# An out projection as plain float32 matmuls in an eight-core transformer and state-space kernel

## The chip, the cores and the metric

The kernel runs as one program on the 8 cores of one Trainium2 chip. The metric is the device time of the slowest core, in microseconds (us), as the median over runs. In the texts TensorE is also PE (PEld is its weight load), VectorE is DVE, ScalarE is ACT, GpSimd is POOL, and SyncE (SP) issues the DMAs.

## What is computed

The input is 2 batches of 2048 tokens with 256 features, in float32. Four blocks follow each other, each with a residual and a layer norm: a channel attention (softmax over a 256 x 256 matrix), an MLP of width 2048 with 4-bit weights, a state-space block of the Mamba-2 kind, and an MLP of width 1024 of which two of every four hidden values are kept. The change is at the end of the third block:

```python
    y = y.reshape(b, L, D_INNER)                    # D_INNER = 512, four heads of 128
    g = y * jax.nn.silu(z)
    y = g * lax.rsqrt(jnp.mean(g * g, axis=-1, keepdims=True) + EPS) * norm_w
    return y @ W_out.T                              # W_out: 256 x 512
```

## The kernel before

Each batch belongs to four cores, and each core owns the last 512 of the 2048 tokens in an order of its own. A core goes through all tokens in five chunks of 4, 4, 4, 2 and 2 tiles of 128 (`TILES`), since the state of the scan must come from the tokens ahead. Only the last two chunks, the "own" ones, `a` = 3 and `b` = 4, yield outputs. `HT` is 2, the tiles of an own chunk.

Nearly all products are taken as three matmuls of reduced float32 (`float32r`), by `exact3`: each operand is split into a high part (a rounded copy) and a low part (the operand less its high part), and the terms high by low, low by high and high by high are added in PSUM. They stand in the profile at lines L70, L71 and L72. A few small products and y_rows are plain float32 matmuls. No engine has a scheduler: the order of each engine's instructions is written out by hand in one block for an engine, and semaphores (`c_...`) order them against each other.

Where the out projection stands in these orders:

- Set-up, in the last blocks of chunk 0: ScalarE scales the 4 heads' weights by the norm weights in place (`ssm_out_scaled`, L813) and copies them to the high part `wo_h` (`ssm_out_hi`); GpSimd makes the low part `wo_l` in two halves (L574) and then `skip_i`, which counts up `c_wch` to 8.
- `gate_rows` (VectorE, L1460) makes the gated rows of a tile, `g_transpose` (TensorE, L2082) transposes them into PSUM, `g_hi` (ScalarE) copies them to `gt_h`, `g_lo` (VectorE, a `lo_part` at L1186) makes `gt_l`, and `out_proj` (TensorE) multiplies: for each of two tiles and four heads three matmuls with 128 x 128 weights and 256 columns moving. `square` (ScalarE, L984) and `inv_rms` (GpSimd, L694 and L696) make the inverse root, and `add_out` (VectorE, L1472) adds the product times it to the rows.
- After `add_out` come the third layer norm (`ln3`, GpSimd's power, `ln3_apply` L1484) and `x3_transpose` (L2105), which feeds the last MLP.

TensorE's order around it, for `a`: `g_transpose(a, 0)`, `g_transpose(a, 1)`, `x2_transpose(b)` (L1885), `out_proj(a, 0)`, `dt_proj(b)` (L1913), `in_proj(b, 4)`, `(b, 0)`, `(b, 1)`, `out_proj(a, 1)`, `in_proj(b, 2)`, `z_proj(b, 0)`, `in_proj(b, 3)`, `decay_sums(b)` (L1944, L1952), `segment_sums(b, 0)` (L2037), `decay_rows(b, 0)`, `segment_sums(b, 1)`. For `b`: `y_rows(b, 1)` (L2069, L2075), `g_transpose(b, 0)`, `g_transpose(b, 1)`, `gate_and_up(0, 1)`, `out_proj(b, 0)`, `out_proj(b, 1)`, `gate_and_up(0, 2)`, `(0, 3)`, `(1, 0)`, `x3_transpose(1)`.

VectorE's order around it, for `a`: `ln2_apply(b)`, `g_lo(a, 0)`, `x2_lo_own(b)`, `new_state(a, 1)`, `g_lo(a, 1)`, `dt_bias_added(b)` (L1341), `dt_one_plus(b)`, `dt_inverse(b)` (L1356, it waits for `um`, GpSimd L601), the convolutions `conv(b, 4)`, `(b, 0)`, `(b, 1)`, `(b, 2)` (L1330). For `b`: `gate_rows(b, 1)`, `g_lo(b, 0)`, `g_lo(b, 1)`, `gated1(0, 1)` (L1496), `mlp1_low_down`, `add_out(b, 0)`, `add_out(b, 1)`, `ln3(b)`. GpSimd's, for `a`: two `mlp1_low` (L701), `inv_rms(a, 1)`, `dt_ratio(b)`.

Of the kernel before, what the change touches and what calls it, by code (L numbers as in the profile page):

```python
# [14 lines left out]
P = 128  # L15
# [59 lines left out]
def build(nc, x_in, xt_in, keep_in, codes, scales, w_in, conv_w, conv_b, dt_bias, a_log, d_skip, norm_w, w_out, w_mlp1, out):  # L75
    ctx = ExitStack()
    with ctx:
# [162 lines left out]

        win_h = sb("win_h", [P, KT, D_IN + HEADS], F32R)
        win_l = sb("win_l", [P, KT, D_IN], F32R)
        wo_h = sb("wo_h", [P, HEADS, H], F32R)
        wo_l = sb("wo_l", [P, HEADS, H], F32R)
        soft_wt = sb("soft_wt", [P, 2, KT * H], F32R)

        rows_at = cursor[0]
# [46 lines left out]
        for i in range(REGIONS):  # L294
# [4 lines left out]
        zs, ee, au_h, au_l, cs, gg = over(  # L299
            region_at[0], ("zs", [P, HT, D_INNER], F32), ("ee", [P, HT, HEADS, P], F32), ("au_h", [P, HT, HEADS, P], F32R),  # L300
            ("au_l", [P, HT, HEADS, P], F32R), ("cs", [P, HT, HEADS, P], F32), ("gg", [P, HT, D_INNER], F32))
        gt_h, gt_l = over(xt_at, ("gt_h", [P, HT, HEADS, P], F32R), ("gt_l", [P, HT, HEADS, P], F32R))
        w1_h, w1_l, w1_raw = [], [], []
        for mb in range(MB):
            h_, l_ = over(region_at[1 + mb], (f"w1_h{mb}", [P, W1_HALF], F32R), (f"w1_l{mb}", [P, W1_HALF], F32R))
# [103 lines left out]
        c_ss = sem("g_square_sum")  # L409
        c_rr = sem("g_inv_rms")  # L410
        c_gT = sem("g_transposed")
        c_gth = sem("gt_hi_ready")
        c_gtl = sem("gt_lo_ready")
        c_o = sem("projected_out")
        c_y3 = sem("y3_ready")
        c_ln3 = sem("ln3_stats")
# [93 lines left out]
        def _(pool):  # L510
# [54 lines left out]
            def ssm_weights_low():  # L565
                for k in range(KT):
                    pool.wait_ge(c_wah, k + 1)
                    pool.tensor_tensor(win_l[:, k], win_raw[:, k], win_h[:, k, 0:D_IN].bitcast(F32), ALU.subtract).then_inc(c_wch, 1)
                pool.tensor_tensor(win_h[:, :, D_IN:], win_raw[:, :, DT_COLS], win_h[:, :, DT_COLS].bitcast(F32),
                                   ALU.subtract).then_inc(c_wch, 1)  # L570
                pool.wait_ge(c_wah, KT + 1)
                for half in range(2):
                    heads = slice(half * HEADS // 2, (half + 1) * HEADS // 2)
                    pool.tensor_tensor(wo_l[:, heads], wo_raw[:, heads], wo_h[:, heads].bitcast(F32), ALU.subtract).then_inc(c_wch, 1)  # L574
                pool.tensor_tensor(skip_i[:], ident.unsqueeze(1).broadcast_to([P, HEADS, P]),
                                   d4[:].unsqueeze(2).broadcast_to([P, HEADS, P]), ALU.mult).then_inc(c_wch, 1)

# [215 lines left out]
        def _(act):  # L793
# [16 lines left out]
            def ssm_out_scaled():  # L810
                act.wait_ge(c_nw, 1)
                for k in range(HEADS):
                    act.activation(wo_raw[:, k], wo_raw[:, k], ACT.Identity, scale=nw[:, k:k + 1]).then_inc(c_wcs, 1)  # L813

            def ssm_out_hi():
                act.wait_ge(c_wcs, HEADS)
                copy(wo_h[:], wo_raw[:]).then_inc(c_wah, 1)

            def xs_hi_first():
                act.wait_ge(s_x_first, 16)  # L820
# [117 lines left out]
            def x_tok(c, t):  # L938
                act.wait_ge(c_tr, TB[c] + t + 1)
                if c + t == 0:  # L940
                    act.wait_ge(c_wch, 8)
                if c > 0:

                    act.wait_ge(c_ds, TB[c])
                if c > PRE:
                    act.wait_ge(c_y, HT * own(c))
                if c > PRE:
                    copy(xtk[:, t].rearrange("p h d -> p (h d)"), tr_ps(c, t)[:]).then_inc(c_xtk, 1)
                else:
                    act.activation(xtk[:, t].rearrange("p h d -> p (h d)"), tr_ps(c, t)[:], ACT.Tanh).then_inc(c_xt, 1)  # L950
# [32 lines left out]
                    act.wait_ge(c_ss, u)  # L983
                act.activation(squares, gg[:, t], ACT.Square, accum_out=ss[:, t:t + 1]).then_inc(c_ss, 1)  # L984

            def g_hi(c, t):
                u = HT * own(c) + t
                act.wait_ge(c_gT, u + 1)
                if u >= HT:
                    act.wait_ge(c_o, u - HT + 1)  # L990
                copy(gt_h[:, t].rearrange("p h t -> p (h t)"), gt_ps[t][:]).then_inc(c_gth, 1)

            def mlp1_high(mb, third):
                cols = slice(third * W1_HALF // 3, (third + 1) * W1_HALF // 3)
# [41 lines left out]
            for c in range(CHUNKS):  # L1036
                p, q = c - 1, c - 2
                for n in range(NB0):
                    gelu(c, n)
                    if c == 0 and n - 1 in DEQUANT_AT:  # L1040
                        weights_hi(DEQUANT_AT[n - 1])
                    if c > 0 and n == 6 + late(p):
                        dt_exp(p)
                    if c + 1 < CHUNKS and n == NB0 - 1:
                        for k in range(KT):
                            at_hi(c + 1, k)
                    h_hi(c, n)
                    if c == 0 and n == 0:
                        weights_hi(3)
                    if c == 0 and n in (12, 13):  # L1050
                        ssm_in_hi(n - 12)
                    if c == 0 and n == 14:
                        ssm_out_scaled()
                    if c == 0 and n == 15:
                        ssm_out_hi()
                    if c + 1 < CHUNKS and n == 3:
                        xt_hi(c + 1)
                    if c > 1 and n == 0:
                        x_tok(q, 2)
                        x_tok(q, 3)  # L1060
                    if c > 0 and n == 4 + late(p):
                        if p < PRE:
                            for k in range(KT):
                                x2_hi(p, k)
                        else:
                            x2_hi_own(p)
                    if c > 0 and n == 6 + late(p):
                        dt_ln(p)
                    if c > 0 and p < PRE:
                        if 5 <= n - late(p) < 5 + XB:  # L1070
                            xbc_in(p, BLOCK_ORDER[n - late(p) - 5])
                        if n == 9 + late(p):
                            decay_sum_in(p)
                        if n == 10 + late(p):
                            conv_tanh(p)
                        if n == 12 + 2 * late(p):
                            x_tok(p, 0)
                        if n == 14 + late(p):
                            x_tok(p, 1)
                    if p == PRE:  # L1080
                        if n == 5:
                            xbc_in(p, 4)
                        if n == 6:
                            xbc_in(p, 0)
                        if n == 7:
                            xbc_in(p, 1)
                        if n == 8:
                            xbc_in(p, 2)
                            xbc_in(p, 3)
                        if n == 10:  # L1090
                            conv_tanh(p)
                            z_silu(p, 0)
                            z_silu(p, 1)
                        if n == 12:
                            decays(p)
                            for t in range(HT):
                                segment_exp(p, t)
                                rows_exp(p, t)
                        if n == 13:
                            x_tok(p, 0)  # L1100
                        if n == 14:
                            x_tok(p, 1)
# [3 lines left out]
            mlp1_high(0, 0)  # L1106
            mlp1_high(0, 1)
            square(a, 0)
            g_hi(a, 0)
            g_hi(a, 1)  # L1110
            x2_hi_own(b)
            square(a, 1)
            dt_exp(b)
# [19 lines left out]
            mlp1_high(1, 1)  # L1133
            mlp1_high(1, 2)
            silu1(0, 0)
            g_hi(b, 0)
            g_hi(b, 1)
            square(b, 0)
            square(b, 1)
            silu1(0, 1)  # L1140
# [43 lines left out]
        def _(dve):  # L1184
# [274 lines left out]
                    dve.wait_ge(c_ss, u - HT + 1)  # L1459
                dve.scalar_tensor_tensor(gg[:, t], y_ps[t][:], 1.0 if c > PRE else 0.5, zs[:, t], ALU.mult, ALU.mult).then_inc(c_g, 1)  # L1460

            def g_lo(c, t):
                dve.wait_ge(c_gth, HT * own(c) + t + 1)
                lo_part(gt_l[:, t].rearrange("p h t -> p (h t)"), gt_ps[t][:],
                        gt_h[:, t].rearrange("p h t -> p (h t)")).then_inc(c_gtl, 1)

            def add_out(c, t):
                u = HT * own(c) + t

# [223 lines left out]
            ln2_stats(b)  # L1693
            gate_rows(a, 1)
            ln2_apply(b)
            g_lo(a, 0)
            x2_lo_own(b)
            new_state(a, 1)
            g_lo(a, 1)
            dt_bias_added(b)  # L1700
            dt_one_plus(b)
            dt_inverse(b)
# [18 lines left out]
            gated1(0, 0)  # L1721
            gate_rows(b, 0)
            gate_rows(b, 1)
            g_lo(b, 0)
            g_lo(b, 1)
            gated1(0, 1)
            mlp1_low_down()
            add_out(b, 0)
# [60 lines left out]
        def _(pe):  # L1789
# [232 lines left out]
            def z_proj(c, t):  # L2022
# [2 lines left out]
                if c == PRE:  # L2025
                    pe.wait_ge(c_cv, TAPS * (XB * c + t + 2))
                else:
                    pe.wait_ge(c_gtl, HT * own(c - 1) + t + 1)
                tok_proj(z_ps[t][:], c, t, slice(0, D_INNER)).then_inc(c_zp, 1)

            def segment_sums(c, t):
# [51 lines left out]
                mm.then_inc(c_gT, 1)  # L2083

            def out_proj(c, t):
                pe.wait_ge(c_wch, 8)
                pe.wait_ge(c_gtl, HT * own(c) + t + 1)
                if c > PRE:

                    pe.wait_ge(c_gm, HT * (own(c) + 1))  # L2090
                    pe.wait_ge(c_bw, TB[c] + 1)
                for h in range(HEADS):
                    mm = exact3(pe, out_ps(c, t), gt_h[:, t, h], gt_l[:, t, h], wo_h[:, h], wo_l[:, h],
                                start=h == 0, stop=h == HEADS - 1)
                mm.then_inc(c_o, 1)


            def x3_transpose(o):
                c = PRE + o
                pe.wait_ge(c_x3, HT * (o + 1))  # L2100

                pe.wait_ge(*((c_ec, HT + 2), (c_gtl, HT + 1))[o])
                for k in range(KT):
                    for t in range(HT):
                        mm = pe.transpose(x3t_ps(o)[:, k * HALF + t * P:k * HALF + (t + 1) * P], rows[c % 2][:, t, k * P:(k + 1) * P], ident)  # L2105
# [23 lines left out]
            def down1(unit, r):  # L2129
# [11 lines left out]
                if mb == 0 and r == 0:  # L2141
# [1 line left out]
                    if o == 0:  # L2143
                        pe.wait_ge(c_e, HT + 1)
                    else:
                        pe.wait_ge(c_gtl, HT * 2)
                at = 2 * RANK * KT * P + r * H
                for t in range(HT):
                    tok = slice(t * P, (t + 1) * P)
# [202 lines left out]
```

## Time and profile before

| | us |
|---|---|
| median of 3 runs | 486.98 (486.18 to 487.18) |
| the profiled execution, its time | 487.5 |
| its span on the slowest core (core 1) | 485.7 |
| spans of the eight cores | 483.5 to 485.7 |
| PE busy / PEld busy | 442.7 / 398.5 |
| DVE / ACT / POOL busy | 331.8 / 204.5 / 136.9 |

The profile is one execution, taken on the slowest core. The span runs from its first instruction to its last; its time also has what lies around that. Matmuls overlap in the pipeline, so the busy time of PE counts the time in which at least one is under way.

### The profile page before, as it was taken

How to read it: one execution, taken by the hardware profiler on the slowest of the kernel's cores; microseconds unless marked ns; L12 is line 12 of the kernel's file. 1: busy time of each engine (PE TensorE's matmuls, PEld its weight loads, DVE VectorE, ACT ScalarE, POOL GpSimd, SP SyncE). 2: the span in 40 equal slices, each digit the busy share in tenths (PEclk: the TensorE clock that was granted, in tenths of full speed). 3: DMA queues.
4: the chain of work that ended last, by engine and by line, in shares of the span. 5: the costliest groups of instructions: out<-in, count | busy, mean ns of one | idle time of the engine just before them, and what ended most of it. 6: DMA issues, size and time to landing. Idle time of an engine off the chain costs nothing.

```text
span 485.7 us, 7714 instructions; the slowest of 8 cores (483.5 to 485.7 us)
## 1 busy us (share of the span) xinstructions
PE 442.7 (91%) x2900; PEld 398.5 (82%) x2900; DVE 331.8 (68%) x706; ACT 204.5 (42%) x406; POOL 136.9 (28%) x203
## 2 busy tenths in 40 slices
PE   5649799999999999999999999999989989699963
PEld 4647688898888888888888899999989978489953
DVE  2786998964647646555664666686658577968995
ACT  3324344545245332423633334644334645654430
POOL 2242420035411120051103006130304236672532
PEclk9966899999999999999999999999979989999996
DMA  8356212110000000000000000000002510000001
GB/s 232 115 139 177 87 45 88 43 45 1 1 0 1 1 0 23 1 1 1 1 1 0 23 2 0 1 1 2 1 1 68 140 54 2 0 2 2 0 1 43
DMA packets 8276, 16.37 MB, mean 34 GB/s; under 512 B 1712, under 2 KB 2736, under 8 KB 8112
## 3 DMA queue, kind: packets, MB, share of 16 engines
q1 hardware_dynamic: 8240, 15.89, 11.5%
q8 instruction: 23, 0.38, 0.3%
q14 instruction: 13, 0.11, 0.1%
HBM read 15.36 MB, written 0.52 MB: 33 GB/s over the span
## 4 chain that ended last, share of the span: by engine, by line
PE 77%; DVE 13%; issue 4%; ACT 2%; DMA 1%; POOL 1%; DVEq 0%; SPq 0%; POOLq 0%; ACTq 0%; PEldq 0%
PE bank L70 23%; PE bank L71 22%; PE bank L72 22%; DVE mag L1195 2%; PE bank L1913 2%; DVE beats L1506 1%; DMA xall<-in_x 1%; PE bank L2014 1%; DVE dab L1532 1%; PE bank L1994 1%; PE bank L2075 1%; PE bank L1838 1%; PE bank L2069 1%; DVE wf L1206 1%; DVE ee L1443 1%
## 5 line engine op out<-in xcount | busy, mean ns | idle before, releaser
L70 PE MATMUL bank<-at_l,w_h 128*128 128x512 f32 (+1 forms) x320 | 113.6, 355 | 0.7 <-DVE at_l L1186 0.7
L71 PE MATMUL bank<-at_h,w_l 128*128 128x512 f32 (+1 forms) x320 | 113.2, 354 | 0.0
L72 PE MATMUL bank<-at_h,w_h 128*128 128x512 f32 (+1 forms) x320 | 112.6, 352 | 0.0
L1290 DVE TENSOR_TENSOR hb<-hb,bank 128x512 f32<-128x512 f32 (+1 forms) x80 | 46.4, 580 | 65.4 <-PE bank L72 51.2
L858 ACT ACTIVATE hb<-bank 128x512 f32<-128x512 f32 (+1 forms) x80 | 40.9, 511 | 99.2 <-PE bank L72 99.2
L70 PE MATMUL bank<-w_l,hh 128*128 128x256 f32 x256 | 75.9, 297 | 6.1 <-DVE hl L1186 6.1
L795 ACT ACTIVATE hh<-hb 128x512 fp32r<-128x512 f32 (+1 forms) x80 | 43.7, 546 | 78.7 <-DVE hb L1290 78.6
L72 PE MATMUL bank<-w_h,hh 128*128 128x256 f32 x256 | 73.0, 285 | 0.0
L71 PE MATMUL bank<-w_h,hl 128*128 128x256 f32 x256 | 73.0, 285 | 0.0
L1186 DVE TENSOR_TENSOR hl<-hb,hh 128x512 fp32r<-128x512 f32 (+1 forms) x80 | 47.8, 598 | 34.6 <-ACT hh L795 34.3
L72 PEld LDWEIGHTS bank<-at_h,w_h 128*128 128x128 f32 x320 | 62.1, 194 | 8.1
L70 PEld LDWEIGHTS bank<-at_l,w_h 128*128 128x128 f32 x320 | 62.2, 194 | 7.7 <-issue 1.0
L71 PEld LDWEIGHTS bank<-at_h,w_l 128*128 128x128 f32 x320 | 62.3, 195 | 5.9
L70 PEld LDWEIGHTS bank<-w_l,hh 128*128 128x128 f32 x256 | 49.4, 193 | 10.6 <-DVE hl L1186 7.6
L71 PEld LDWEIGHTS bank<-w_h,hl 128*128 128x128 f32 x256 | 49.6, 194 | 1.5
L72 PEld LDWEIGHTS bank<-w_h,hh 128*128 128x128 f32 x256 | 49.5, 193 | 0.0
L1330 DVE SCALAR_TENSOR_TENSOR xc<-bank,cw,xc 128x509 f32<-128x509 f32 (+5 forms) x60 | 38.5, 642 | 2.0
L795 ACT ACTIVATE w_h<-wf 128x512 fp32r<-128x512 f32 x24 | 14.7, 630 | 25.7 <-DVE wf L1206 25.7
L638 POOL TENSOR_TENSOR ewt<-base_e,decay_sum 128x24 f32<-128x24 f32 x3 | 12.6, 4193 | 39.7 <-ACT decay_sum L795 39.7
L543 POOL TENSOR_TENSOR veb<-mvb,eps 128x2 f32<-128x2 f32 (+1 forms) x7 | 1.4, 196 | 73.5 <-DVE mvb L1270 73.5
L543 POOL TENSOR_TENSOR ve<-mv,eps 128x2 f32<-128x2 f32 (+1 forms) x7 | 1.7, 248 | 71.4 <-DVE mv L1270 71.4
L537 POOL TENSOR_TENSOR w_l<-wf,w_h 128x512 fp32r<-128x512 f32 x8 | 10.9, 1383 | 30.9 <-ACT w_h L795 30.9
(251 smaller groups left out, 935.5 us busy)
## 6 DMA issues: line engine op xcount, KB each, us to landing
wq<-in_codes SPq DMA_DIRECT2D x12, 256.0 KB, 2.7
sc<-in_scales SPq DMA_DIRECT2D x12, 256.0 KB, 3.0
w_raw<-in_w_mlp SPq DMA_DIRECT2D x6, 512.0 KB, 7.0
xall<-in_x SPq DMA_DIRECT2D x3, 512.0 KB, 8.1
xt_raw<-in_xt SPq DMA_DIRECT2D x3, 512.0 KB, 11.2
win_raw<-in_w_in SPq DMA_DIRECT2D x1, 1156.0 KB, 8.2
xall<-in_x SPq DMA_DIRECT2D x2, 256.0 KB, 3.1
wo_raw<-in_w_out SPq DMA_DIRECT2D x1, 512.0 KB, 9.8
```

Of the source, the lines that this page charges most:

```text
L70: pe.matmul(out, w_hi, m_lo, start=start, stop=False, **kw)
L71: pe.matmul(out, w_lo, m_hi, start=False, stop=False, **kw)
L72: return pe.matmul(out, w_hi, m_hi, start=False, stop=stop, **kw)
L537: pool.tensor_tensor(w0_l[r][:, i, nib], wf[:, nib], w0_h[r][:, i, nib].bitcast(F32), ALU.subtract).then_inc(s_wlo, 1)
L638: pool.tensor_tensor(ewt[:, c % 2, w], base_e[:, w], decay_sum[:, w], ALU.pow).then_inc(c_ea, 1)
L795: return act.activation(dst, src, ACT.Copy)
L858: act.activation(hb[:, n % 2, 0:TOK[c]], gate_ps(c, n), ACT.Gelu_apprx_tanh).then_inc(s_gelu, 1)
L1186: return dve.tensor_tensor(dst, src, hi.bitcast(F32), ALU.subtract)
L1195: dve.tensor_scalar(mag[:, nib], wq[:, u], 28 - 4 * nib, 6, ALU.logical_shift_left, ALU.arith_shift_right).then_inc(s_deq, 1)
L1290: dve.tensor_tensor(hb[:, n % 2, 0:TOK[c]], hb[:, n % 2, 0:TOK[c]], up_ps(c, n), ALU.mult).then_inc(s_h, 1)
L1330: dve.scalar_tensor_tensor(sums[:, late:], xbc_ps(c, j)[:, 0:n - late], cw[:, j, tap:tap + 1], sums[:, late:], ALU.mult, ALU.add).then_inc ...
L1913: mm = pe.matmul(to, x, w, start=k == 0 and m == 0, stop=k == KT - 1 and m == 1, skip_group_check=True)
```

## The change

The out projection of the own chunks is computed with plain float32 matmuls instead of three reduced ones. The scaled weights go to one float32 tile `wo`, and the transposed gated rows to one float32 tile `gt`. The high and low parts of both, with the instructions that made them, are gone: `ssm_out_hi` on ScalarE, two subtractions on GpSimd and four `g_lo` on VectorE. What waited for a low part of the rows (`c_gtl`) waits for the copy (`c_gtc`), and `out_proj` waits for the scaling (`c_wcs`). The orders of the engines are otherwise kept.

```diff
-        wo_h = sb("wo_h", [P, HEADS, H], F32R)
-        wo_l = sb("wo_l", [P, HEADS, H], F32R)
+        wo = sb("wo", [P, HEADS, H], F32)
...
-        gt_h, gt_l = over(xt_at, ("gt_h", [P, HT, HEADS, P], F32R), ("gt_l", [P, HT, HEADS, P], F32R))
+        gt, = over(xt_at, ("gt", [P, HT, HEADS, P], F32))
...
-                pool.wait_ge(c_wah, KT + 1)
-                for half in range(2):
-                    heads = slice(half * HEADS // 2, (half + 1) * HEADS // 2)
-                    pool.tensor_tensor(wo_l[:, heads], wo_raw[:, heads], wo_h[:, heads].bitcast(F32), ALU.subtract).then_inc(c_wch, 1)
...
-                    act.activation(wo_raw[:, k], wo_raw[:, k], ACT.Identity, scale=nw[:, k:k + 1]).then_inc(c_wcs, 1)
-
-            def ssm_out_hi():
-                act.wait_ge(c_wcs, HEADS)
-                copy(wo_h[:], wo_raw[:]).then_inc(c_wah, 1)
+                    act.activation(wo[:, k], wo_raw[:, k], ACT.Identity, scale=nw[:, k:k + 1]).then_inc(c_wcs, 1)
...
             def x_tok(c, t):
                 act.wait_ge(c_tr, TB[c] + t + 1)
                 if c + t == 0:
-                    act.wait_ge(c_wch, 8)
+                    act.wait_ge(c_wch, 6)
...
-            def g_hi(c, t):
+            def g_copy(c, t):
                 u = HT * own(c) + t
                 act.wait_ge(c_gT, u + 1)
                 if u >= HT:
                     act.wait_ge(c_o, u - HT + 1)
-                copy(gt_h[:, t].rearrange("p h t -> p (h t)"), gt_ps[t][:]).then_inc(c_gth, 1)
+                copy(gt[:, t].rearrange("p h t -> p (h t)"), gt_ps[t][:]).then_inc(c_gtc, 1)
...
-            def g_lo(c, t):
-                dve.wait_ge(c_gth, HT * own(c) + t + 1)
-                lo_part(gt_l[:, t].rearrange("p h t -> p (h t)"), gt_ps[t][:],
-                        gt_h[:, t].rearrange("p h t -> p (h t)")).then_inc(c_gtl, 1)
...
             def out_proj(c, t):
-                pe.wait_ge(c_wch, 8)
-                pe.wait_ge(c_gtl, HT * own(c) + t + 1)
+                pe.wait_ge(c_wcs, HEADS)
+                pe.wait_ge(c_gtc, HT * own(c) + t + 1)
                 if c > PRE:
 
                     pe.wait_ge(c_gm, HT * (own(c) + 1))
                     pe.wait_ge(c_bw, TB[c] + 1)
                 for h in range(HEADS):
-                    mm = exact3(pe, out_ps(c, t), gt_h[:, t, h], gt_l[:, t, h], wo_h[:, h], wo_l[:, h],
-                                start=h == 0, stop=h == HEADS - 1)
+                    mm = pe.matmul(out_ps(c, t), gt[:, t, h], wo[:, h], start=h == 0, stop=h == HEADS - 1)
                 mm.then_inc(c_o, 1)
```

## Rows read from the trace of the kernel before

**Rows 1.** The page's head and its first part: busy us, share, instructions.

```profile
span 485.7 us, 7714 instructions; the slowest of 8 cores (483.5 to 485.7 us)
...
PE 442.7 (91%) x2900; PEld 398.5 (82%) x2900; DVE 331.8 (68%) x706; ACT 204.5 (42%) x406; POOL 136.9 (28%) x203
```

**Rows 2.** The chain that ended last, 380 to 486: start, us, what.

```profile
414.78 0.57 ACT xc L897
...
434.63 0.12 PE bank L71
...
447.58 0.39 ACT dg L1006
```

**Rows 3.** Timeline, tile gt_l and busy windows (us, PE, PEld, DVE, ACT, POOL, PEclk).

```profile
435.31 0.19 PEld L70 LDWEIGHTS bank<-wo_l,gt_h 128*128 128x128 f32 x1
...
438.19 0.19 PEld L70 LDWEIGHTS bank<-x2t_l,w_h 128*128 128x128 f32 x1
...
438.51 0.88 DVE L1472 SCALAR_TENSOR_TENSOR rows<-bank,rr,rows 128x256 f32<-128x256 f32 x2 [0.41 <-PE bank L72]
...
438.23 0.56 POOL L696 TENSOR_TENSOR rr<-rr,m_half 128x1 f32<-128x1 f32 x1
...
438.20:448.00 9.80, 9.80 (x85) 9.80 (x84) 8.35 (x25) 4.16 (x12) 1.46 (x3) 1.00 0.00 1
...
L1186 DVE TENSOR_TENSOR gt_l<-bank,gt_h x4: 679/692/692, 404.4 to 434.8; 128x512 fp32r<-128x512 f32 x4
...
436.55 0.42 DVE L1496 TENSOR_TENSOR dh<-dg,bank 128x256 f32<-128x256 f32 x1 [1.02 <-ACT dg L1006]
```

**Rows 4.** Timeline of plain float32 weight loads and wide reduced matmuls, and one window.

```profile
426.88 0.97 PEld L2069 LDWEIGHTS bank<-xtk,ee 128*128 128x128 f32 x8 [0.92 <-DVE ee L1450]
...
394.30:395.50 1.20, 1.20 (x7) 1.20 (x7) 0.88 (x3) 0.67 (x2) 0.65 (x1) 0.50 0.02 7
...
394.51 0.23 PEld L2018 LDWEIGHTS bank<-xtk,bw 128*64 128x64 f32 x1
...
395.57 0.23 PEld L2018 LDWEIGHTS bank<-xtk,bw 128*64 128x64 f32 x1
...
418.91 0.40 PE L70 MATMUL bank<-win_l,x2t_h 128*128 128x512 f32 x1
...
420.07 0.40 PE L72 MATMUL bank<-win_h,x2t_h 128*128 128x512 f32 x1
...
427.66 0.19 PEld L2069 LDWEIGHTS bank<-xtk,ee 128*128 128x128 f32 x1
...
427.97 0.18 PEld L2075 LDWEIGHTS bank<-state,cs 64*128 64x128 f32 x1
```

**Rows 5.** Timeline of the first stretch, 402 to 420 us.

```profile
404.55 4.73 POOL L701 TENSOR_TENSOR w_l<-w_raw,w_h 128x1024 fp32r<-128x1024 f32 x2 [1.62 <-DVE rows L1307]
...
405.18 0.19 PEld L70 LDWEIGHTS bank<-wo_l,gt_h 128*128 128x128 f32 x1 [0.24 <-issue]
...
406.71 0.19 PEld L1913 LDWEIGHTS bank<-win_h,x2t_h 128*128 128x128 f32 x1
...
408.49 0.16 DVE L1341 TENSOR_TENSOR d<-bank,dtb 128x8 f32<-128x8 f32 x1
...
410.02 0.20 POOL L601 TENSOR_TENSOR um<-du,ones 128x8 f32<-128x8 f32 x1
...
414.22 0.37 PE L1952 MATMUL bank<-adt,ones 128*128 128x8 f32 x2
...
417.55 0.19 PEld L2037 LDWEIGHTS bank<-au_h,below_r 128*128 128x128 f32 x1 [1.75 <-POOL au_l L672]
```

**Rows 6.** Timeline of the set-up at the end of chunk 0.

```profile
116.79 1.06 ACT L795 ACTIVATE wo_h<-wo_raw 128x1024 fp32r<-128x1024 f32 x1
...
117.93 2.54 POOL L574 TENSOR_TENSOR wo_l<-wo_raw,wo_h 128x512 fp32r<-128x512 f32 x2 [6.06 <-ACT wo_h L795]
...
118.60 0.60 ACT L858 ACTIVATE hb<-bank 128x512 f32<-128x512 f32 x1 [0.75 <-PE bank L72]
```

More of the change, by code:

```diff
@@ L411, in build @@
         c_gT = sem("g_transposed")
-        c_gth = sem("gt_hi_ready")
-        c_gtl = sem("gt_lo_ready")
+        c_gtc = sem("gt_copied")
         c_o = sem("projected_out")
@@ L1053, in _ @@
                         ssm_out_scaled()
-                    if c == 0 and n == 15:
-                        ssm_out_hi()
                     if c + 1 < CHUNKS and n == 3:
@@ L1108, in _ @@
             square(a, 0)
-            g_hi(a, 0)
-            g_hi(a, 1)
+            g_copy(a, 0)
+            g_copy(a, 1)
             x2_hi_own(b)
@@ L1135, in _ @@
             silu1(0, 0)
-            g_hi(b, 0)
-            g_hi(b, 1)
+            g_copy(b, 0)
+            g_copy(b, 1)
             square(b, 0)
@@ L1695, in _ @@
             ln2_apply(b)
-            g_lo(a, 0)
             x2_lo_own(b)
             new_state(a, 1)
-            g_lo(a, 1)
             dt_bias_added(b)
@@ L1723, in _ @@
             gate_rows(b, 1)
-            g_lo(b, 0)
-            g_lo(b, 1)
             gated1(0, 1)
@@ L2027, in z_proj @@
                 else:
-                    pe.wait_ge(c_gtl, HT * own(c - 1) + t + 1)
+                    pe.wait_ge(c_gtc, HT * own(c - 1) + t + 1)
                 tok_proj(z_ps[t][:], c, t, slice(0, D_INNER)).then_inc(c_zp, 1)
@@ L2100, in x3_transpose @@
                 pe.wait_ge(c_x3, HT * (o + 1))
-                pe.wait_ge(*((c_ec, HT + 2), (c_gtl, HT + 1))[o])
+                pe.wait_ge(*((c_ec, HT + 2), (c_gtc, HT + 1))[o])
                 for k in range(KT):
@@ L2145, in down1 @@
                     else:
-                        pe.wait_ge(c_gtl, HT * 2)
+                        pe.wait_ge(c_gtc, HT * 2)
                 at = 2 * RANK * KT * P + r * H
```

## The prediction

> **What bounds the kernel now.** I read the page first. The profiled core is busy on TensorE for 442.7 of its 485.7 us, VectorE for 331.8 [rows 1]. Such a share says little about this change, which touches four groups of matmuls at 405 to 411 us and 435 to 438 us. So the chain that ended last comes next [rows 2]. In it the reader is to see two different stretches. At 414.78 us it runs through ScalarE's and VectorE's convolution work, and TensorE waits for that: it stands idle for 1.75 us until 417.55 [rows 5]. From 434.63 us on it is TensorE alone, one matmul behind the other (the small pieces between are left out by the view), and from 447.58 us on ScalarE and VectorE: the sparsity step of the last MLP. Two of the four groups lie in the first stretch, ahead of TensorE's wait; the other two lie in the second, inside the unbroken row of matmuls.
>
> **The groups' price before.** The second pair, out_proj(b, 0) and out_proj(b, 1), begins with the weight load at 435.31 and is over when the next matmul's load begins at 438.19 [rows 3]: 2.88 us for 24 passes (2 groups, 4 heads, 3 terms), 0.120 each. No idle time lies ahead of it or behind it.
>
> **The groups' price after.** The change leaves 4 plain float32 matmuls of 256 columns in a group. The trace has none of 256 columns; it has some of 128. y_rows has 4 of them ahead of its first wait, and the view counts 8: a plain float32 matmul is recorded as two passes, each with a weight load of its own [rows 4]. So a group becomes 8 passes and the pair 16, where 24 stood. What does a pass cost? With the clock granted at half (0.50), six loads of L2018 take from 394.51 to 395.57, five steps of 0.212 us, for 128 columns. At 1.2 GHz that is 254 clocks, two for a column. At full clock a load of the next group stands 1.09 us behind the first of eight, 0.136 each [rows 4]. A pass of 256 columns should then take 512 clocks, as long as a reduced (fp32r) pass of 512 columns, and those have rows: 418.91 to 420.07 in five steps is 0.232 us each [rows 4]. The 512 clocks alone are 0.213. I take 0.225, so 16 passes are 3.6 us. There is also a gap behind a group. The first of eight loads begins at 426.88 and the last at 427.66, so a step inside is 0.11; the next group's begins at 427.97, 0.31 behind the last [rows 4]: some 0.2 us that the reduced groups don't have. A longer pass may cover part of it, so I take 0.15 for each of two groups, 0.3 in all. The sum is 3.6 + 0.3 = 3.9 against 2.88: +1.0 us.
>
> The bounds. Below: a pass of 256 columns costs what a reduced one does, 0.120, so 16 cost 1.92 and TensorE is done 0.96 earlier. That can't be passed on: the additions at L1472 wait for the group, and the second of them for GpSimd's inverse at 438.23 to 438.79 too. It began at 438.95, if the two share their 0.88 us evenly. So the chain gains at most some 0.15 us. Above: the whole slot of a 128-column pass doubled, gap and all, 0.272; 16 are 4.35, +1.5 us.
>
> On the way stands a rule. The steps of L2018 show that a plain float32 matmul occupies the array for four clocks a column, against three for the three reduced passes it replaces [rows 4]. The Trainium skill says the same (FP8 and Floating Point Precision, TensorE Precision Notes): true float32 is four passes, high by high, high by low, low by high and low by low. By that rule 32 pass times of 0.120 are 3.84 against 2.88, +0.96 us; the rows give +1.0. It speaks against the change, which drops one copy and one subtraction but puts back the low by low term.
>
> **Is the second pair on the path?** Everything behind it hangs on its end. On VectorE the additions begin at 438.51 after 0.41 us of idle time that TensorE ended [rows 3]; then come the statistics, GpSimd's power, the normalised rows and the transpose of them on TensorE. In 438.2 to 448.0, 9.8 us, TensorE is busy for 9.80 and VectorE for 8.35 [rows 3]; VectorE's idle rest lies ahead of the normalised rows, where it waits for that power. Both are moved by the same amount, since TensorE's own matmuls (gate_and_up) are simply queued behind the pair, and from 447.58 the chain goes on through both [rows 2]. I find no timer of its own in the tail that could swallow it. So +1.0 goes to the end.
>
> **What VectorE gives back.** Four subtractions of 0.69 us go [rows 3]. In the second stretch the last begins at 434.8 and ends at 435.5; the next work on VectorE, gated1(0, 1), began at 436.55 after 1.02 us of waiting for ScalarE, whose copies and squares remain. TensorE did not wait for the low parts: they were done before it reached the pair's second group. Nothing. In the first stretch the second subtraction stood just ahead of the dt steps (L1341 at 408.49). These could begin some 0.1 us earlier, when dt_proj is ready: it starts at 406.71 now, and 0.5 later when out_proj(a, 0) is longer. But their next step, um, waits for GpSimd, which is busy with 4.73 us of w_l from 404.55 and then with inv_rms, and begins um at 410.02 [rows 5]. VectorE's inverse and the convolutions follow. So nothing again, neither won nor lost.
>
> **The first pair, hidden.** out_proj(a, 0) begins at 405.18 and dt_proj at 406.71 [rows 5]; out_proj(a, 1) is alike (12 passes). By the same sum they cost +1.0 us. The cover is this: dt_proj 0.5 later makes L1341 ready at about 408.3, still ahead of 408.49; in_proj's results are read by ScalarE only behind the dt chain; and TensorE ends its queue, decay_sums among it, 1.0 later than 414.22 [rows 5]. So the first tile's segment sums start up to 1.0 later. TensorE, which waited 1.75 us and began the second tile's at 417.55 only when VectorE's fourth convolution was done, has room for that [rows 5]. The slack is 1.75 us against 1.0, less what the first tile's own wait for GpSimd took up before. With the cover gone it costs up to another 1.0.
>
> **The set-up work.** ScalarE loses one copy of 1.06 us at 116.79 and GpSimd two subtractions, 2.54 us from 117.93 [rows 6]. The four scalings write another tile and keep their length. ScalarE's next step, the gelu at 118.60, waited 0.75 us for TensorE and so did not need the room. GpSimd has only skip_i behind it. TensorE runs through the whole stretch. Nothing, and no DMA moves: each waits where it did. The copy out of PSUM stays one instruction of 0.60 us, writing float32 instead of fp32r. The new waits are for work done 290 us earlier (c_wcs) or for the copy that the subtraction itself waited for (c_gtc).
>
> **The sum.** +1.0 (second pair) + 0 (first pair) + 0 (VectorE) + 0 (set-up) on a profiled execution whose span is 485.7 us and whose time is 487.5, 1.8 around it. The runs have a median of 486.98 (486.18 to 487.18), half a microsecond under the profiled one. I add the difference to the median: 488.0 us, +0.21%. That is at the very bound of 0.2%, 0.97 us, about what a measurement of this kernel can tell from no change.
>
> **The rivals.** (1) Nothing comes through: a pass of 256 columns is cheap (near 0.120, or up to 0.18, the pair's old total), and the chain is held by VectorE and GpSimd. 486.8 to 487.0. For it: the trace has no such pass. Against it: the step of 0.212 at half clock. 0.14. (2) Both pairs pay, because the first stretch has less room than I count: 486.98 + 2.0 = 489.0. For it: dt_proj's margin is 0.2 us, and the chain runs near. It decides when dt_proj ends some 0.5 us later than I say, or TensorE over 1.7 late at 417.55. 0.12. (3) Faster: the set-up work was not free, in that ScalarE's copy of 1.06 us at 116.79 held up the first gelu of the next chunk on the core that sets the end. Its price is at most the copy, 485.9 us. It decides where the 0.75 us of waiting ahead of the gelu is zero. The row speaks against it. 0.08. The forecast: 0.62, by itself 487.6 to 488.5 (pass of 0.213 to 0.232, gap 0 to 0.2 for each group: +0.5 to +1.25, and a little for the slowest core of eight, whose spans are 483.5 to 485.7 [rows 1]). The last 0.04 is for what I don't see.
>
> The range takes in rival 1 and the upper bound of the pass (+1.5, 488.5), with some room toward rival 2: 486.8 to 488.9. Slower by over 0.2%: a little over half of the forecast's 0.62, rival 2 and a part of the rest: 0.48. Within 0.2%: the other half and rival 1: 0.42. Faster: 0.10.
>
> **What would show it.** Sixteen passes in the second pair with steps of 0.21 to 0.23 us, and 3.7 to 4.1 us from its first load to the next matmul's. The additions at L1472 and the dg step of 447.58 both about 1.0 later, measured from the pair's first load; TensorE's wait ahead of the second segment sums down from 1.75 to some 0.7 and still ended by VectorE; um still begun right behind inv_rms. I am wrong if a pass takes 0.12 to 0.18, if the second segment sums start behind TensorE's own queue, or if the tail past that dg step is shorter or longer than 485.7 - 447.58 = 38.1 us by more than a few tenths.

## The result and the profile after

The changed kernel takes 487.77 us (median of 22 runs, 487.16 at the fastest), the kernel before beside it 487.04 (22 runs, 486.18 at the fastest). The ratio is 1.0016, 95% interval 1.0008 to 1.0023: +0.73 us by the medians, slower by less than 0.2%. The forecast had 488.0 us and +1.0. In some executions the cores of one die run at a lower clock and take some per cent longer; ratios and intervals leave these out, and so do the times of the experiments below.

The page of the changed kernel, its head and first part, answers to [rows 1]. The lines below carry new numbers, since the change removed lines: 2072 is out_proj, 1455 the additions behind it, 2016 the segment sums, 695 to 606 and 609 GpSimd's steps w_l, dq and dm.

```profile
span 485.8 us, 7675 instructions; the slowest of 8 cores (482.0 to 485.8 us)
...
PE 445.0 (92%) x2884; PEld 400.0 (82%) x2884; DVE 330.8 (68%) x702; ACT 203.8 (42%) x405; POOL 134.4 (28%) x201
```

TensorE has 16 matmul records fewer and is busy 2.3 us longer. Now the second pair, which answers to [rows 3]: weight loads, VectorE, and the chain that ended last.

```profile
435.26 3.33 PEld L2072 LDWEIGHTS bank<-wo,gt 128*128 128x128 f32 x16
438.62 0.19 PEld L70 LDWEIGHTS bank<-x2t_l,w_h 128*128 128x128 f32 x1
...
439.04 0.88 DVE L1455 SCALAR_TENSOR_TENSOR rows<-bank,rr,rows 128x256 f32<-128x256 f32 x2 [0.99 <-PE bank L2072]
...
435.55 3.46 PE bank L2072 x16
...
448.10 0.39 ACT dg L996
```

Sixteen passes stand where 24 stood. In the chain they take 3.46 us, 0.216 each, and no gap stands between the two groups or behind them. From the first load to the next matmul's it is only 3.36, against 2.88: that load begins with the pair's last pass (438.62 both), so the last pass isn't in either figure. The additions come 3.78 us behind the pair's first load; before it was 3.20. The dg step comes 12.84 us behind that load, before 12.27. So +0.57 to 0.58, handed on whole. From dg to the end of the span it is 37.7 us, before 38.1. That is no gain: from the additions to VectorE's last step it is 43.8 to 43.9 us in both, and what follows that step takes 3.0 to 3.6 us from core to core in both (3.35 on the core shown before, 2.98 on this one).

The first stretch, which answers to [rows 5]. First four more lines of the kernel before, then the changed one:

```profile
410.63 0.20 POOL L612 TENSOR_TENSOR dq<-de,drec 128x8 f32<-128x8 f32 x1
410.98 0.20 POOL L615 TENSOR_TENSOR dm<-dq,dl 128x8 f32<-128x8 f32 x1
...
414.82 1.04 POOL L670 TENSOR_TENSOR au_h<-upto,adt_h 128x512 fp32r<-128x512 f32 x1
...
415.36 0.53 DVE L1326 TENSOR_TENSOR xc<-xc,hfix 128x3 f32<-128x3 f32 x1
```

```profile
404.21 4.71 POOL L695 TENSOR_TENSOR w_l<-w_raw,w_h 128x1024 fp32r<-128x1024 f32 x2 [1.62 <-DVE rows L1295]
...
404.57 1.60 PEld L2072 LDWEIGHTS bank<-wo,gt 128*128 128x128 f32 x8
406.37 0.19 PEld L1892 LDWEIGHTS bank<-win_h,x2t_h 128*128 128x128 f32 x1 [0.20 <-DVE x2t_l L1174]
...
407.95 0.99 DVE L1334 SCALAR_TENSOR_TENSOR dax<-d 128x8 f32<-128x8 f32 x1
...
408.88 0.18 POOL L688 TENSOR_TENSOR rr<-ss,eps_rms 128x1 f32<-128x1 f32 x1
...
409.67 0.21 POOL L595 TENSOR_TENSOR um<-du,ones 128x8 f32<-128x8 f32 x1
...
410.27 0.20 POOL L606 TENSOR_TENSOR dq<-de,drec 128x8 f32<-128x8 f32 x1
410.92 0.20 POOL L609 TENSOR_TENSOR dm<-dq,dl 128x8 f32<-128x8 f32 x1 [0.45 <-POOL dq L606]
...
414.74 1.04 POOL L664 TENSOR_TENSOR au_h<-upto,adt_h 128x512 fp32r<-128x512 f32 x1
...
415.27 0.53 DVE L1314 TENSOR_TENSOR xc<-xc,hfix 128x3 f32<-128x3 f32 x1
...
417.46 0.19 PEld L2016 LDWEIGHTS bank<-au_h,below_r 128*128 128x128 f32 x1 [1.74 <-POOL au_l L666]
```

The cores don't share a clock time, so I measure from a common event, VectorE's gate_rows(a, 1): 403.13 in the profile before, 402.80 here. out_proj(a, 0) starts 0.28 us earlier by that measure (1.77 instead of 2.05), its eight passes take 0.29 longer than the twelve, and dt_proj starts where it did (3.57, before 3.58): both times right behind VectorE's x2t_l, which ends at 3.52. The dt steps are ready 0.6 us earlier, yet the small VectorE step dax lasts 0.99 us (before 0.41), until GpSimd's w_l is over, so GpSimd begins um only 0.02 earlier (6.87, before 6.89). Then dm comes 0.65 us behind dq; in the trace of the kernel before it was 0.35, on all eight cores alike. Neither of its inputs is late: ScalarE's dl is over at 409.87, dq at 410.47, and dm begins at 410.92. The delay goes on through GpSimd's later steps to its second au_h, which ends at 12.98 instead of 12.74 (medians of the cores), and with it ends VectorE's 3-column addition (L1314) ahead of the fourth convolution. The additions add_out(a, 0) follow: they begin 1.48 to 1.49 us behind the end of that au_h in every kernel of the table below.

Over the cores the whole difference can be put in three distances (median of eight cores, us): A, from gate_rows(a, 1) to add_out(a, 0); B, from there to gate_rows(b, 1); C, from there to add_out(b, 0). From there to VectorE's last step the medians agree within 0.03. The table holds all kernels of this study; "time" is the ratio to the kernel before, on the same chip. It is near the ratio of the means; in 4 and 5, whose runs fall into two groups, that is less than the ratio of the medians.

| kernel | A | B | C | time, 95% interval |
|---|---|---|---|---|
| before | 14.23 | 15.41 | 5.75 | 1 |
| the change | 14.46 | 15.42 | 6.33 | 1.0016, 1.0008 to 1.0023 |
| 1, GpSimd padded | 14.19 | 15.41 | 6.33 | 1.0019, 1.0003 to 1.0034 |
| 2, first pair only | 14.20 | 15.42 | 5.75 | 0.9995, 0.9980 to 1.0009 |
| 3, second pair only | 14.23 | 15.42 | 6.33 | 1.0011, 0.9996 to 1.0025 |
| 4, before, w_l moved | 13.74 | 15.42, three cores 18.8 | 5.75 | 1.0034, 1.0012 to 1.0056 |
| 5, as 2, w_l moved | 13.15 | 15.4 to 16.0 | 5.75 | 1.0013, 0.9994 to 1.0032 |
| 6, as 4, idle time filled | 13.75 | 15.41 | 5.75 | 0.9992, 0.9979 to 1.0006 |
| 7, as 5, idle time filled | 13.15 | 15.69 | 5.75 | 0.9986, 0.9975 to 0.9996 |
| 8, the change and one instruction | 14.17 | 15.41 | 6.33 | a profile alone |
| 9, as 7, filled with less | 13.14 | 15.42 | 5.75 | 0.9969, 0.9956 to 0.9982 |
| 10, as 9, filled elsewhere too | 13.14 | 15.42 | 5.76 | 0.9900, 0.9881 to 0.9919 |
| 11, the change, w_l moved, filled | 13.21 | 15.41 | 6.33 | 0.9981, 0.9967 to 0.9995 |

For the change, A gives +0.23 and C +0.58: 0.8 us, and +0.73 was measured.

### The profile page after: what moved, and what is told of

Same layout as the page of the kernel before. It is cut to its first block, busy times and chain, and to the rows that moved or that the text cites. A ratio compares the mean times of both kernels' runs of the same rounds, so it can differ in the third digit from the quotient of the medians.

```text
span 485.8 us, 7675 instructions; the slowest of 8 cores (482.0 to 485.8 us)
## 1 busy us (share of the span) xinstructions
PE 445.0 (92%) x2884; PEld 400.0 (82%) x2884; DVE 330.8 (68%) x702; ACT 203.8 (42%) x405; POOL 134.4 (28%) x201
## 4 chain that ended last, share of the span: by engine, by line
PE 75%; DVE 14%; issue 4%; ACT 2%; POOL 2%; DMA 1%; DVEq 0%; SPq 0%; POOLq 0%; ACTq 0%; PEldq 0%
PE bank L70 22%; PE bank L71 21%; PE bank L72 21%; DVE mag L1183 2%; DVE beats L1489 1%; DMA xall<-in_x 1%; PE bank L1993 1%; PE bank L1892 1%; DVE dab L1515 1%; PE bank L1973 1%; POOL w_l L695 1%; PE bank L2054 1%; PE bank L1997 1%; PE bank L1817 1%; PE bank L2048 1%
```

## The experiments

**1. The changed kernel with GpSimd's two subtractions back**, writing a tile that nobody reads.

```diff
+                pool.wait_ge(c_wcs, HEADS)
+                for half in range(2):
+                    heads = slice(half * HEADS // 2, (half + 1) * HEADS // 2)
+                    pool.tensor_tensor(wo_pad[:, heads], wo_raw[:, heads], wo[:, heads], ALU.subtract).then_inc(c_wch, 1)
...
-                    act.wait_ge(c_wch, 6)
+                    act.wait_ge(c_wch, 8)
```

> The changed kernel, with GpSimd's two subtractions of the set-up put back (they write a tile that nobody reads). The added work is hidden (2.5 us at 118 us). Theory: the changed kernel's 0.25 us in the first stretch comes from GpSimd's own instruction stream, which is two instructions shorter and stalls between dq and dm (0.65 us from start to start in place of 0.35); with the two back, dm follows dq by 0.35, add_out(a, 0) begins 14.2 us after gate_rows(a, 1) in place of 14.46, and the kernel is 0.25 us faster than the changed one: +0.6 us against the kernel before. Rival: the stall comes from the plain matmuls of out_proj(a, 1) or from VectorE's missing subtractions; then dm stays at 0.65 and the time at +0.8.

488.36 us against 487.37, ratio 1.0019, so about +0.9 us where +0.6 was expected. Its time doesn't show the 0.25 us that the kernel should gain on the changed one: the interval reaches from +0.1 to +1.7. Its trace does. GpSimd's steps:

```profile
410.36 0.20 POOL L611 TENSOR_TENSOR dq<-de,drec 128x8 f32<-128x8 f32 x1
410.70 0.20 POOL L614 TENSOR_TENSOR dm<-dq,dl 128x8 f32<-128x8 f32 x1
```

0.34 us from dq to dm, on every core, and A is back at 14.19. C stays at 6.33. So with two instructions more, 290 us earlier, the stall is gone. That the +0.23 of the change has this source is shown in A, not in the time.

**2. Only the first pair plain**, in the kernel before; the second keeps its three products.

```diff
-            g_lo(a, 0)
...
-            g_lo(a, 1)
...
+                    if c == PRE:
+                        mm = pe.matmul(out_ps(c, t), gt[:, t, h], wo[:, h], start=h == 0, stop=h == HEADS - 1)
+                        continue
```

> The kernel before with only the first pair, out_proj(a, 0) and (a, 1), as plain float32 matmuls; the second keeps its three reduced terms. GpSimd's stream is that of the kernel before. Theory: the first pair is hidden and the stall is GpSimd's own: no change against the kernel before (within 0.1 us), add_out(a, 0) 14.2 us behind gate_rows(a, 1), second pair 2.88 us. Rival: plain matmuls or the missing subtractions in the first stretch cost 0.25 us there: +0.25 us, dm 0.65 behind dq.

487.28 us against 487.37, ratio 0.9995. TensorE and VectorE do what they do in the changed kernel:

```profile
404.99 1.60 PEld L2097 LDWEIGHTS bank<-wo,gt 128*128 128x128 f32 x8
...
406.80 0.19 PEld L1913 LDWEIGHTS bank<-win_h,x2t_h 128*128 128x128 f32 x1 [0.20 <-DVE x2t_l L1188]
...
408.37 0.98 DVE L1348 SCALAR_TENSOR_TENSOR dax<-d 128x8 f32<-128x8 f32 x1
...
410.69 0.20 POOL L614 TENSOR_TENSOR dq<-de,drec 128x8 f32<-128x8 f32 x1
411.03 0.20 POOL L617 TENSOR_TENSOR dm<-dq,dl 128x8 f32<-128x8 f32 x1
```

The pair's longer passes and the freed VectorE time leave A at 14.20. The first pair costs nothing. Here GpSimd keeps all its instructions, and dm has no stall. TensorE's queue ahead of the first tile's segment sums ends 0.30 us later than before (decay_sums at 11.36 instead of 11.06), and its wait for GpSimd there falls from 0.44 to 0.10: that wait was the room.

**3. Only the second pair plain.**

```diff
-            g_lo(b, 0)
-            g_lo(b, 1)
...
+                    if c == PRE + 1:
+                        mm = pe.matmul(out_ps(c, t), gt[:, t, h], wo[:, h], start=h == 0, stop=h == HEADS - 1)
+                        continue
```

> The kernel before with only the second pair, out_proj(b, 0) and (b, 1), plain. Theory: the pair takes 16 passes of 0.2155 = 3.45 us in place of 2.88, and the whole of it reaches the end: +0.57 us (1.0012). Rival: the changed kernel's loss is spread over both pairs: +0.3 us.

487.78 us against 487.37, ratio 1.0011, +0.5 us. The time's interval takes in no change; the distances are clear: A is that of the kernel before, C +0.58. The loads:

```profile
436.59 3.33 PEld L2097 LDWEIGHTS bank<-wo,gt 128*128 128x128 f32 x16
439.95 0.19 PEld L70 LDWEIGHTS bank<-x2t_l,w_h 128*128 128x128 f32 x1
```

3.36 us from the first load to the next matmul's, as in the changed kernel. This is the lasting cost of the change.

**4. The kernel before with one w_l subtraction of GpSimd moved** from ahead of the dt steps to behind the weights of B.

```diff
             mlp1_low(0, 0)
-            mlp1_low(0, 1)
...
+            mlp1_low(0, 1)
```

> The kernel before with one step of GpSimd moved: mlp1_low(0, 1), 2.37 us, from ahead of inv_rms(a, 1) to behind b_weights(b), where GpSimd stands idle. Theory: GpSimd's 4.73 us of w_l hold VectorE's dax (0.41 to 0.99 us for 8 columns, always ending with the w_l step) and um, and through them the whole first stretch. With one of the two steps away dax takes 0.2, um begins 0.4 us earlier, the convolutions too, and the kernel is 0.3 to 0.4 us faster. Rival: something else (ScalarE's exp, dt_proj) is as late, or the moved step collides with VectorE's work at 417 to 419 us: no change or slower.

A fell by 0.49 us on every core: GpSimd did stand ahead of um. The VectorE step dax, which lasted 0.41 us, lasts 0.17:

```profile
407.29 0.17 DVE L1346 SCALAR_TENSOR_TENSOR dax<-d 128x8 f32<-128x8 f32 x1
```

But the time is 490.11 us against 487.37, where 0.3 to 0.4 less was expected: nine of eleven runs took 489.4 to 490.8 us, two took 486.1 and 486.5. In the profiled one, on five cores B is 15.4 and the span 483.3 to 484.8; on cores 3, 4 and 7 B is 18.8 and the span 487.7 to 488.2. Busy windows (us, PE, PEld, DVE, ACT, POOL, PEclk, DMA) of core 0, then of core 4:

```profile
420.00:425.00 5.00, 3.52 (x27) 2.74 (x27) 4.97 (x12) 4.27 (x8) 2.09 (x2) 1.00 0.00 0
425.00:430.00 5.00, 5.00 (x40) 4.64 (x40) 3.44 (x11) 1.80 (x3) 4.13 (x3) 1.00 0.00 0
```

```profile
420.00:425.00 5.00, 3.06 (x19) 2.43 (x20) 4.49 (x10) 3.81 (x8) 2.58 (x2) 0.80 0.00 0
425.00:430.00 5.00, 5.00 (x22) 4.45 (x23) 4.02 (x12) 3.38 (x4) 2.64 (x2) 0.50 0.00 0
430.00:435.00 5.00, 5.00 (x29) 4.66 (x29) 1.00 (x2) 0.39 (x1) 5.00 (x3) 0.67 0.00 0
```

On core 4 the granted clock is at half, 1.2 GHz, from 423.0 to 433.3 us. TensorE idled there for 1.75 us up to 416.96, 1.79 up to 421.22 and 0.95 up to 423.78, and the clock fell within the last; core 0 idled as long (1.74, 1.77, 0.96) and kept 2.4 GHz. So the idle stretches alone don't decide; that they are what puts a core at risk is for experiment 6 to show. The slowest of eight cores sets the time, so one core in half clock is enough.

**5. Experiments 2 and 4 together.**

> The first pair plain (second pair left in three fp32r products) and GpSimd's second w_l subtraction moved behind the weights of B. Theory that the low parts of the first pair cost nothing because VectorE waits for GpSimd anyway: with GpSimd out of the way the VectorE time that the change frees (0.69 us of gt_l ahead of dt) begins to count, so the offset from gate_rows(a,1) to add_out(a,0) is below the 13.74 us of the reorder alone, by 0.2 to 0.6 us. Rival, that ScalarE and the projections end the wait: 13.74 again. In the whole time, however, the reorder alone lost 3.4 us on three of eight cores to a stretch at half clock behind 423 us; if that comes here too the time is 489 to 490, else 486.3.

487.89 us against 486.85, ratio 1.0013; seven runs from 486.0 to 489.0. A is 13.15, 0.6 below experiment 4: GpSimd now waits for VectorE ahead of um (1.29 us, in experiment 4 1.86), so VectorE's earlier dt steps count. Of the two subtractions it is the second that gives this, 0.6 us just ahead of the dt steps; without the first VectorE only waits longer for ScalarE ahead of x2t_l (1.50 us instead of 0.90). But the clock fell again: five cores have a stretch of 3.4 us at half clock between 419 and 427, and B is 15.9 to 16.0 on them instead of 15.4. The kernel before has such a stretch too, on three cores between 417 and 425, where B is 15.4 to 15.5.

**6 and 7. Experiments 4 and 5 with TensorE's idle time filled**: ten matmuls whose result nobody reads, six ahead of the second segment sums and four ahead of the last z projection, which then overwrites the same bank.

```diff
+            def warm(c, t, n):
...
+                for _ in range(n):
+                    pe.matmul(z_ps[t][:], x2t_h[:, 0, t * P:(t + 1) * P], win_h[:, 0, 0:D_INNER], start=True, stop=True)
...
+            warm(b, 1, 6)
             segment_sums(b, 1)
             decay_rows(b, 1)
+            warm(b, 1, 4)
             z_proj(b, 1)
```

> The kernel before with the reorder on GpSimd and ten unneeded fp32r matmuls of 512 columns in TensorE's two idle stretches ahead of the second segment sums (1.74 us, six of them) and ahead of the last z projection (four; the wait of 1.3 us for ct behind it). Nothing of the results changes. Theory: the 3.4 us that three cores of the reorder lost is the clock alone, which falls after TensorE idled; with the idle time filled no core loses them, and the time is 0.5 us under the kernel before, 486.5. Rival, that the fall has nothing to do with this idle time: some cores still lose 3.4 us, 489 to 490. A second rival: the added matmuls overrun the idle time, +0.3 us or more on each core.

> The same ten matmuls in the kernel with the first pair plain and GpSimd reordered. By the theory 0.5 us under the kernel before from the reorder and 0.2 to 0.6 more from the VectorE time freed, no core with a long stretch at half clock: 486.0 to 486.4. If the clock still falls on some cores: 489 to 490.

Experiment 6 took 486.59 us and experiment 7 485.93, against 486.85; for 6 the interval takes in no change, and the expected 0.5 us of gain is seen in A alone. In neither has any of the eight cores a granted clock under 1.00 between 400 and 460 us. The kernels of 4 and 6 differ by the fill alone, and the long B of three cores is gone: what experiment 4 lost was TensorE's clock. In 7, B is 15.69: the six matmuls ran past their idle stretch, which is 1.0 us long in experiment 5 and 1.75 in 4.

**8. The changed kernel with one tiny GpSimd instruction more.**

```diff
+                pool.memset(pad[:], 0.0)
```

> The changed kernel with one tiny GpSimd instruction more behind its set-up (a memset of one column). Theory that the 0.3 us stall of GpSimd's step dm comes from where that instruction lies in GpSimd's stream: one instruction more moves it, dq to dm is 0.35 us on every core as in the kernel before, and add_out(a,0) comes 14.2 us behind gate_rows(a,1); another GpSimd step may show 0.65 in its place. Rival, that the stall belongs to the changed timing in this stretch: 0.65 again and 14.46.

```profile
410.95 0.20 POOL L608 TENSOR_TENSOR dq<-de,drec 128x8 f32<-128x8 f32 x1
411.29 0.20 POOL L611 TENSOR_TENSOR dm<-dq,dl 128x8 f32<-128x8 f32 x1
```

0.34 us on every core, and A is 14.17. One instruction of 0.1 us, 290 us ahead, is enough, and up to dq this stretch runs as in the changed kernel (um at 6.87 in both). So the stall goes with what stands ahead of dm in GpSimd's stream. What happens there no run shows; no other step of this stretch was late instead.

**9. As 7, with four matmuls instead of six.**

```diff
-            warm(b, 1, 6)
+            warm(b, 1, 4)
```

> First pair plain, GpSimd reordered, and four unneeded matmuls instead of six ahead of the second segment sums (four still ahead of the last z projection). With six, these sums came 0.45 us behind the end of the third convolution step and gate_rows(b,1) 15.7 us behind add_out(a,0) instead of 15.4. Theory: the six overran their idle stretch; with four the offset is 15.4 again, which with 13.15 us from gate_rows(a,1) to add_out(a,0) makes 1.07 us less than the kernel before, 485.9, with no half-clock stretch between 415 and 430. Rival: two matmuls fewer are too few to keep the clock, and some cores show a half-clock stretch there again, with 0.5 us or 3.4 us lost on them: 486.5 to 489.

485.53 us against 487.17, ratio 0.9969. B is 15.42 on all cores, and the clock holds at 1.00 from 400 to 460.

**10. As 9, with two more places filled**: twelve matmuls ahead of the dt projection and seven ahead of a down projection.

```diff
+                            for _ in range(12):
+                                pe.matmul(x2t_ps(p, 0), x2t_h[:, 0, 0:P], x2t_h[:, 0, 0:HALF], start=True, stop=True)
                         dt_proj(p)
...
                             x_token_major(p, 1)
+                            pe.wait_ge(c_ec, HT)
+                            for _ in range(7):
+                                pe.matmul(ln_5[:], x2t_h[:, 0, 0:P], win_h[:, 0, 0:D_INNER], start=True, stop=True)
```

> The same with twelve more unneeded matmuls ahead of the dt projection of the last full chunk (TensorE idle 1.8 us before 354) and seven ahead of the up projection before 389 (idle 2.3 us), after each of which nearly every core runs 3.3 us at half clock. Theory that the clock falls because TensorE idled: both stretches go, a core saves about 1.7 us for each, as far as TensorE sets the pace there, and the time is 482.5 to 484. Rival: the clock falls there whatever TensorE does, or the fall only moves on: 485.9 or more.

482.16 us (four runs) against 487.17, ratio 0.9900: 5.0 us faster than the kernel before, the fastest of all and a little under the expected 482.5 to 484. Windows of the kernel before, then of this one, same columns:

```profile
352.00:355.00 3.00, 1.17 (x11) 0.99 (x9) 2.63 (x7) 0.60 (x2) 0.00 (x0) 0.98 0.01 3
355.00:358.00 3.00, 3.00 (x15) 3.00 (x15) 0.92 (x4) 0.80 (x3) 0.00 (x0) 0.50 0.02 5
...
390.00:393.00 3.00, 1.87 (x13) 1.88 (x14) 2.49 (x7) 2.08 (x5) 0.34 (x2) 0.91 0.37 126
```

```profile
352.00:355.00 3.00, 2.93 (x24) 2.68 (x22) 2.61 (x7) 1.00 (x3) 0.00 (x0) 1.00 0.01 3
355.00:358.00 3.00, 2.92 (x26) 2.80 (x25) 1.53 (x8) 1.04 (x3) 0.00 (x0) 1.00 0.00 0
...
390.00:393.00 3.00, 3.00 (x25) 2.70 (x25) 2.50 (x7) 1.25 (x4) 0.39 (x1) 1.00 0.01 3
```

Before, TensorE idles for 1.8 us up to 354.4 and then runs 15 matmuls in 3 us at half clock; filled, it runs 26 at 2.4 GHz. On all eight cores the granted clock is 1.00 from 335 to 460. Against experiment 9 the two stretches together gave 485.53 - 482.16 = 3.4 us.

**11. The whole change on the kernel of experiment 9**, both pairs plain.

> The whole change (both pairs plain) with GpSimd reordered and the four and four unneeded matmuls. Theory that the second pair alone costs, 0.57 us, and the first nothing: 13.15, 15.4 and 6.33 us for the three offsets, 486.4, 0.5 us above the same kernel with only the first pair plain and still under the kernel before. If the stall of GpSimd's step dm shows, 0.3 us more. Rival, that the whole change costs something else beside: more than 487.

486.11 us against 487.17, ratio 0.9981. It stands 0.58 us above experiment 9, as expected; C shows 0.58 of it and A 0.07. There is no stall of dm (0.35 us behind dq); but the next step, dsum, comes 0.34 to 0.35 us behind dm on all eight cores, where it is 0.28 in all other kernels, and this is the 0.07 of A. The moved w_l makes GpSimd's stream ahead of both one instruction shorter: dsum is here the 193rd record of GpSimd in the trace, as dm is in the changed kernel. In the kernel before the 193rd is dq, and it isn't late, so the place alone doesn't explain the stall either.

## Why the prediction was right, and where not

**The second pair** was forecast at 3.6 us for 16 passes and 0.3 for two gaps, 3.9 against 2.88, +1.0. The mechanism holds; experiment 3 shows it alone. The term was mis-sized: a pass is 0.216, not 0.225, and there is no gap. 16 x 0.216 = 3.46, and 3.46 - 2.88 = +0.58. The value next to the bare 512 clocks at 2.4 GHz (0.213) was the right one. I had taken the gap from y_rows, whose passes of 128 columns step at 0.11; passes of 256 columns cover it. The Trainium skill (TensorE: Matmul & The Clock Gate, "Wait — 56ns, not 53.3ns?") has 215.7 ns from start to start for 512 columns at full clock, and the 0.216 of this trace agrees, for a plain float32 pass of 256.

**Four passes against three.** By that rule the pair was to take 3.84 us, +0.96. It took 3.46. The count agrees with the trace, 0.432 us for 256 columns at 2.4 GHz being four clocks a column; the multiplier was wrong: the 0.120 of a reduced pass is more than 256 clocks (0.107), so two longer passes cost less than four times 0.120.

**On the path.** Right. Additions, dg step and the rest moved by 0.57 to 0.58.

**VectorE gives back nothing.** Right in the sum, wrong in a reason. "TensorE did not wait for the low parts" does not hold for the first pair: out_proj(a, 0) started 0.28 us earlier without them. The 0.24 us marked "issue" ahead of it in [rows 5] was that wait, for a subtraction that ended at 405.07. This paid for its longer passes, and dt_proj, which stood behind x2t_l before and after, was not 0.5 later but where it was. What kept the gain from counting was GpSimd, as said, and experiments 4 and 5 show it: w_l moved, A falls by 0.49, and the freed VectorE time by another 0.6.

**The first pair hidden.** Right in the outcome: experiment 2, A 14.20 against 14.23. But TensorE's queue was only 0.3 us longer, not 1.0, and the room was not the 1.75 us that I had named. That wait stayed at 1.74, since the first tile's segment sums ahead of it waited for GpSimd and took up the 0.3 (0.44 us before, 0.10 in experiment 2; in the changed kernel GpSimd is itself 0.24 later, and 0.38 is left). VectorE ended the long wait, as forecast, though the line names au_l: that was over at 416.77, the fourth convolution at 417.34, just ahead of the load at 417.46.

**The set-up free.** Wrong, in a way I had not thought of. Taking two instructions from GpSimd's stream left dm 0.3 us late, +0.23 in A. Experiments 1 and 8 show that the shorter stream is the cause; why it is, stays open.

**The sum.** Forecast +1.0 + 0; measured +0.58 and +0.23 in the distances, +0.73 in the time. Two misses of 0.4 down and 0.2 up leave the total 0.2 to 0.3 us off. That it came so near is in part luck: the second miss has nothing to do with the first.

**The signs.** Kept: sixteen passes with a step of 0.21 to 0.23 us, um right behind inv_rms. Missed: 3.7 to 4.1 us from the pair's first load to the next matmul's (3.36), additions and dg 1.0 later (0.58), the wait down to 0.7 (1.74).

## What to carry to other kernels

A plain float32 matmul of 256 columns costs two passes of 0.216 us against three of 0.120 for the split into reduced products: 20% more TensorE time, but no subtraction (the copy out of PSUM stays). Use it where TensorE waits anyway (the first pair, which gains 0.6 us once GpSimd is out of the way), and not where TensorE is the chain (the second pair). Look first for rows of half clock behind TensorE's idle time: filling two idle stretches with matmuls that nobody reads was worth 3.4 us, six times what the second pair costs. With two others filled the reorder, a loss of 0.3% by itself, lost nothing (0.9992, interval 0.9979 to 1.0006), and with the first pair plain it gained 0.3% (experiment 9).

## What the runs showed of the hardware that I had not expected

**A small VectorE step waits for the end of a GpSimd step.** dax, 128x8, lasts 0.17 us when GpSimd is idle and 0.98 or 0.99 when w_l runs; it ends with w_l (408.94 and 408.92 us in the changed kernel). The 3-column additions of the convolutions do the same: up to 0.55 us beside au_h and au_l, 0.12 alone. The conv steps of 253 columns that read PSUM don't. The Trainium skill (SBUF — State Buffer, "SBUF: two separate sides") says that a VectorE instruction with two SBUF inputs and a GpSimd one that reads SBUF take a shared port pair in turns, each for its whole length. The trace agrees. In the view such a wait is no idle time; it stands as a long instruction.

**GpSimd's stall.** One step of 0.2 us comes 0.3 late on all eight cores, and one instruction more ahead of it in the stream takes that away. The same step in the four chunks ahead is not late (0.34 to 0.37 us behind dq).

**The clock on equal work.** In experiment 4 three of eight cores with the same idle stretches fell to 1.2 GHz for 10.2 us, the others not at all between 400 and 460. A profile of one of those five alone would have shown the reorder as a gain of 0.5 us.
